# A slot-to-token map from one-hot matmuls, a gather by token, and expert results added into x's rows in memory

### Which function is being tuned?

```python
h = _layernorm(x) * (1 + cb) + sb
x = x + gb * _L0_ffn_ref(h, Wr, W1, W2, W3)     # gb: one row for each of the 4 batches
...
def _L0_ffn_ref(x, Wr, W1, W2, W3):             # 8 experts, 2 of them for each token, hidden size 384
    gate_logits = xf @ Wr
    w, idx = jax.lax.top_k(gate_logits, 2)
    w = jax.nn.softmax(w, axis=-1)
    comb = jnp.sum(w[:, :, None] * jax.nn.one_hot(idx, 8), axis=1)
    h = jnp.einsum('nc,ech->neh', xf, W1)
    g = jnp.einsum('nc,ech->neh', xf, W3)
    y = jnp.einsum('neh,ehc->nec', jax.nn.silu(h) * g, W2)
    return jnp.einsum('nec,ne->nc', y, comb)
```

### What was edited?

The route no longer scatters rows. It stores the normalised rows by token in memory, and beside each row four numbers (token, two numbers for the weight, first expert). The slot of each copy is split into a tile and a lane; VectorE builds one-hot rows of both, GpSimd multiplies the tile's by the token number, and 64 matmuls, accumulated in one bank, give for each slot the token it holds. The first experts gather their tiles from the rows by token with indirect DMAs on GpSimd. VectorE scales each result by weight and gate row (ScalarE copied it before), and GpSimd adds it with an indirect DMA into the token's row of x in memory; each add waits until the one before it has landed. The scan phase stores x there, and no longer fills the slots of the first experts with zeros. Attention loads x from memory and takes its statistics; the fetches and the weighting are gone.

```diff
             def fill(c, g):
...
+                first_row = c * (FILL1 * P) + g * 2 * P
+                part = d["slots1"][first_row:first_row + 2 * P, :].rearrange("(a p) e -> p a e", p=P)
+                sp.dma_start(part, zeros_over(2, ROW)).then_inc(S["filled"], 16)
+
+            def store_x(c):
+                sp.wait_ge(S["out_added"], (c + 1) * 2)
+                rows = d["sums0"][c * CH:(c + 1) * CH, :].rearrange("(j p) e -> p j e", p=P)
+                sp.dma_start(rows, sh.x[:, c * CT:(c + 1) * CT]).then_inc(sh.x_stored, 16)
...
+                    if i % 2 and i // 2 < FILL1 // 2:
                         fill(c, i // 2)
+                    if c and i == GC - 3:
+                        store_x(c - 1)
...
-                    sp.dma_start(h_rows[:, bass.ds(b * TPB + th * CT, CT), :], row8[:, th * CT:(th + 1) * CT, :]).then_inc(rows_copied[th], 16)
+                    rows = d["rows0"][bass.ds(b * T + th * CH, CH), 0:E].rearrange("(j p) e -> p j e", p=P)
+                    sp.dma_start(rows, row8[:, th * CT:(th + 1) * CT, :]).then_inc(rows_copied[th], 16)
...
+            sp.wait_ge(meta_ready, 1)
+            with nc.allow_non_contiguous_dma(reason="four numbers a row"):
+                sp.dma_start(d["rows0"][:, E:].rearrange("(t p) c -> p t c", p=P), meta[:]).then_inc(meta_stored, 16)
+            for th in range(CPB):
+                sp.wait_ge(rows_copied[th], 16 * B + 1)
+            sp.wait_ge(meta_stored, 16)
...
-            pool.wait_ge(slots_ready, 1)
-            for th in range(CPB):
-                pool.wait_ge(rows_copied[th], 16 * B + 1)
-
-            for i in range(TILES):
-                for k in range(2):
-                    nc.gpsimd.indirect_dma_start(out=d["slots0"], out_offset=bass.IndirectOffsetOnAxis(ap=sh.slot_of[:, k, i:i + 1], axis=0),
-                                                 in_=h_rows[:, i, :], in_offset=None).then_inc(scattered, 16)
-            pool.wait_ge(scattered, 2 * TILES * 16)
...
+
+            of_token = lambda b: token[:, b * TPB:(b + 1) * TPB].rearrange("p (k t o) -> p k t o", k=1, o=1).broadcast_to([P, 2, TPB, TILES0])
+            for b in range(B):
+                pool.wait_ge(block_hot, b + 1)
+                nc.gpsimd.tensor_tensor(hot_block[:, b % 2], hot_block[:, b % 2], of_token(b), ALU.mult).then_inc(block_set, 1)
...
+            for b in range(B):
+                pe.wait_ge(lane_hot, b + 1)
+                pe.wait_ge(block_set, b + 1)
+                for k in range(2):
+                    for j in range(TPB):
+                        last = nc.tensor.matmul(held_ps[:], hot_lane[:, b % 2, k, j, :], hot_block[:, b % 2, k, j, :],
+                                                start=(b == 0 and k == 0 and j == 0), stop=(b == B - 1 and k == 1 and j == TPB - 1))
+                last.then_inc(held_done, 1)
 
...
+            link(nc.vector.tensor_copy(meta[:, :, 0], token[:]))
+            dve.wait_ge(exp_ready, 1)
+            link(nc.vector.tensor_scalar(wsum[:], sh.weight[:, 1], 1.0, None, ALU.add))
+            link(nc.vector.reciprocal(sh.weight[:, 0], wsum[:]))
+            link(nc.vector.tensor_tensor(meta[:, :, 2], sh.weight[:, 1], sh.weight[:, 0], ALU.mult))
+            nc.vector.tensor_tensor(meta[:, :, 1], sh.weight[:, 0], meta[:, :, 2], ALU.subtract).then_inc(meta_ready, 1)
...
-            nc.vector.tensor_copy(sh.slot_of[:], slot[:]).then_inc(slots_ready, 1)
-            dve.wait_ge(exp_ready, 1)
-            link(nc.vector.tensor_scalar(wsum[:], sh.weight[:, 1], 1.0, None, ALU.add))
-            link(nc.vector.reciprocal(sh.weight[:, 0], wsum[:]))
-            link(nc.vector.tensor_tensor(sh.weight[:, 1], sh.weight[:, 1], sh.weight[:, 0], ALU.mult))
-
+            link(nc.vector.tensor_copy(slot_i[:], slot[:]))
+            link(nc.vector.tensor_scalar(slot_i[:], slot_i[:], 7, None, ALU.arith_shift_right))
+            link(nc.vector.tensor_copy(block_of[:], slot_i[:]))
+            link(nc.vector.scalar_tensor_tensor(out=lane_of[:], in0=block_of[:], scalar=float(-P), in1=slot[:], op0=ALU.mult, op1=ALU.add))
+            wide = lambda a, b, n: a[:, :, b * TPB:(b + 1) * TPB].rearrange("p k (t o) -> p k t o", o=1).broadcast_to([P, 2, TPB, n])
+            every = lambda a, n: a[:].rearrange("p (k t o) -> p k t o", k=1, t=1).broadcast_to([P, 2, TPB, n])
+            for b in range(B):
+                if b >= 2:
+                    dve.wait_ge(held_done, b - 1)
+                nc.vector.tensor_tensor(hot_block[:, b % 2], wide(block_of, b, TILES0), every(block_at, TILES0), ALU.is_equal).then_inc(block_hot, 1)
+                nc.vector.tensor_tensor(hot_lane[:, b % 2], wide(lane_of, b, P), every(lane, P), ALU.is_equal).then_inc(lane_hot, 1)
+            dve.wait_ge(held_done, B)
+            link(nc.vector.tensor_scalar(sh.gather_i[:], held_ps[:], -1.0, 0.0, ALU.add, ALU.max))
+            link(nc.vector.tensor_copy(held[:], held_ps[:]))
+            link(nc.vector.tensor_scalar(empty[:], held[:], 0.0, None, ALU.is_equal))
+            link(nc.vector.scalar_tensor_tensor(out=empty[:], in0=empty[:], scalar=spare[:, 0:1], in1=held[:], op0=ALU.mult, op1=ALU.add))
+            link(nc.vector.tensor_scalar(sh.add_i[:], empty[:], -1.0, None, ALU.add))
+            for b in range(1, B):
+                link(nc.vector.tensor_scalar(sh.later[:, b - 1], held[:], float(b * T), None, ALU.is_gt))
...
-            def load(j, r):
-                if not early(j, U):
-                    sp.wait_ge(x_turned, j - U + 1)
-                sp.dma_start(xs[:, r], d["slots0"][bass.ds(j * P, P), :]).then_inc(x_in[r], 16)
-
-            def store(j, r):
-                sp.wait_ge(y_copied, j + 1)
-                sp.dma_start(d["outs0"][bass.ds(j * P, P), :], ys[:, r]).then_inc(y_out[r], 16)
-
...
+        @block.gpsimd
+        def _(pool):
+            def gather(j):
+                if j >= U:
+                    pool.wait_ge(x_turned, j - U + 1)
+                    pool.wait_ge(weight_chain, 2 * (j - U + 1))
+                nc.gpsimd.indirect_dma_start(out=xs[:, j % U, :], out_offset=None, in_=d["rows0"],
+                                             in_offset=bass.IndirectOffsetOnAxis(ap=sh.gather_i[:, j:j + 1], axis=0)).then_inc(x_in[j % U], 16)
+
+            def add(j):
+                pool.wait_ge(y_copied, j + 1)
+                if j:
+                    pool.wait_ge(added, j * 16)
+                nc.gpsimd.indirect_dma_start(out=d["sums0"], out_offset=bass.IndirectOffsetOnAxis(ap=sh.add_i[:, j:j + 1], axis=0),
+                                             in_=ys[:, j % U, :], in_offset=None, compute_op=ALU.add).then_inc(added, 16)
+
+            AHEAD, BEHIND = 3, 3
+            for j in range(AHEAD):
+                gather(j)
+            pool.wait_ge(sh.x_stored, 16 * B * CPB)
+            for j in range(TILES0 + BEHIND):
+                if j + AHEAD < TILES0:
+                    gather(j + AHEAD)
+                if j >= BEHIND:
+                    add(j - BEHIND)
+            pool.wait_ge(added, TILES0 * 16)
...
-            def copy_y(j, r, q):
-                act.wait_ge(y_done, j + 1)
-                if not early(j, U):
-                    act.wait_ge(y_out[r], q * 16 + 1)
-                nc.scalar.copy(ys[:, r], y_ps[:]).then_inc(y_copied, 1)
...
+            def read_weight(j, r, q):
+                dve.wait_ge(x_in[r], q * 16 + 16)
+                if not early(j, U):
+                    dve.wait_ge(y_copied, j - U + 1)
+                at = weight[:, r:r + 1]
+                nc.vector.scalar_tensor_tensor(out=at, in0=xs[:, r, E + 3:E + 4], scalar=sh.owner[:, bass.ds(j, 1)], in1=xs[:, r, E + 1:E + 2],
+                                               op0=ALU.is_equal, op1=ALU.mult).then_inc(weight_chain, 1)
+                dve.wait_ge(weight_chain, j * 2 + 1)
+                nc.vector.tensor_tensor(at, at, xs[:, r, E + 2:E + 3], ALU.add).then_inc(weight_chain, 1)
+
+            def gate_rows(j, r):
+                for b in range(1, B):
+                    before = sh.mods[:, 2, 0, :] if b == 1 else gate_row[:, r, :]
+                    if b > 1:
+                        dve.wait_ge(gate_chain, j * (B - 1) + b - 1)
+                    nc.vector.scalar_tensor_tensor(out=gate_row[:, r, :], in0=sh.mods[:, 1, b, :], scalar=sh.later[:, b - 1, bass.ds(j, 1)], in1=before,
+                                                   op0=ALU.mult, op1=ALU.add).then_inc(gate_chain, 1)
+
+            def scale_y(j, r):
+                dve.wait_ge(y_done, j + 1)
+                dve.wait_ge(gate_chain, (j + 1) * (B - 1))
+                dve.wait_ge(weight_chain, (j + 1) * 2)
+                if not early(j, U):
+                    dve.wait_ge(added, (j - U + 1) * 16)
+                nc.vector.scalar_tensor_tensor(out=ys[:, r], in0=y_ps[:], scalar=weight[:, r:r + 1], in1=gate_row[:, r, :],
+                                               op0=ALU.mult, op1=ALU.mult).then_inc(y_copied, 1)
+
             def body(j, r, q):
```

(152 more changed lines are left out.)

4 lines of the change are left out of this document (removed).

### What does the profiler show before the change?

The page is one execution under the profiler, slowest core; times in us unless marked ns, Lnnn a source line. Parts: engine busy times, 40 slices in busy tenths (PEclk is TensorE's granted clock), DMA queues, the critical chain, the costliest instruction groups (busy, mean ns, idle before and its releaser), DMA issues. The chain is left out here.

```text
span 3117.0 us, 37717 instructions
## 1 busy us (share of the span) xinstructions
PE 2633.4 (84%) x11376; PEld 1725.6 (55%) x11377; DVE 2089.7 (67%) x4427; ACT 1157.2 (37%) x2271; POOL 1148.6 (37%) x494
## 2 busy tenths in 40 slices
PE   6788888888877508999399999999999999929998
PEld 3233333343333505777267767766777777727776
DVE  4999999999998501222377758784777577535554
ACT  4556566656643202222133413341344143201111
POOL 1798898898896160000210001020102000224444
PEclk8899999999998558999699999999999999959999
DMA  4455555654553522111300000010000000024553
GB/s 152 170 165 166 181 171 153 188 174 150 188 182 108 208 95 88 59 60 57 114 21 8 1 18 18 1 35 22 15 1 28 14 1 1 28 97 110 130 129 69
DMA packets 148491, 278.70 MB, mean 89 GB/s; under 512 B 16060, under 2 KB 101868, under 8 KB 147692
## 3 DMA queue, kind: packets, MB, share of 16 engines
q1 hardware_dynamic: 127052, 238.85, 24.0%
q0 software_dynamic: 20736, 35.80, 5.1%
q10 hardware_dynamic: 544, 2.10, 0.2%
HBM read 210.03 MB, written 62.47 MB: 87 GB/s over the span
## 5 line engine op out<-in xcount | busy, mean ns | idle before, releaser
L678 POOL TENSOR_TENSOR dbx<-u,b_all 128x2048 f32<-128x2048 f32 x128 | 578.3, 4532 | 105.5 <-DVE u L752 51.6
L418 PE MATMUL y_ps<-hc,ident 128*128 128x512 f32 x768 | 403.7, 642 | 119.8 <-DVE hc L832 118.9
L571 ACT ACTIVATE da_ps<-delta,a_neg 128x512 f32<-128x512 f32 x512 | 346.2, 688 | 322.8 <-DVE hc L832 316.9
L1577 POOL DMA_INDIRECT at_y<-outs,slot_of x64 | 63.0, 984 | 820.3 <-DVE x L1862 457.9
L1822 ACT COPY at_pt<-at_pt_ps 128x512 f32<-128x512 f32 (+3 forms) x384 | 171.3, 481 | 505.5 <-PE at_pt_ps L1712 504.1
L418 PEld LDWEIGHTS y_ps<-hc,ident 128*128 128x128 f32 x768 | 139.4, 198 | 346.8 <-DVE hc L832 250.9
L1608 POOL DMA_INDIRECT slots<-at_r_rows,slot_of x64 | 64.3, 1004 | 672.9 <-DVE slot_of L1960 654.6
L1724 PE MATMUL at_o_ps<-at_pt,at_v 128*128 128x128 f32 x2304 | 299.9, 276 | 2.9 <-DVE at_attn L2034 2.9
L1701 PE MATMUL at_s_ps<-at_qk 128*128 128x512 f32 (+3 forms) x768 | 292.4, 491 | 5.0 <-DVE at_v L2010 3.1
L1724 PEld LDWEIGHTS at_o_ps<-at_pt,at_v 128*128 128x128 f32 x2304 | 277.5, 192 | 11.6 <-issue 11.3
L1812 ACT ACTIVATE at_probs<-at_s_ps,at_small 128x128 f32<-128x128 f32 (+7 forms) x256 | 191.5, 748 | 232.6 <-DVE at_small L2021 232.4
(11 more groups left out here) (291 smaller groups left out, 4659.3 us busy)
## 6 DMA issues: line engine op xcount, KB each, us to landing
b_all<-bc_rows SPq DMA_DIRECT2D x128, 512.0 KB, 4.6
c_all<-bc_rows SPq DMA_DIRECT2D x128, 512.0 KB, 5.2
e_w<-L_ffn_w SPq DMA_DIRECT2D x32, 512.0 KB, 5.3
slots<-zeros SPq DMA_DIRECT2D x40, 260.0 KB, 6.1
e_xs<-slots SPq DMA_DIRECT2D x16, 650.0 KB, 7.2
slots<-zeros SPq DMA_DIRECT2D x24, 384.0 KB, 6.3
w<-L_ffn_W SPq DMA_DIRECT2D x24, 384.0 KB, 8.9
e_xs<-slots SPq DMA_DIRECT2D x72, 128.0 KB, 2.0
```

Source lines behind the costliest of these rows:

```text
L418: mm = nc.tensor.matmul(y_ps[par][:], sh.ident[:], hc[:, at % RING_H, :], start=False, stop=last)
L571: nc.scalar.activation(da_ps[s % RING_DA][:], delta[:, c % 2, m, :], ACT.Exp, scale=sh.a_neg[:, m, n:n + 1]).then_inc(S["da_ready"], 1)
L678: nc.gpsimd.tensor_tensor(dbx[:, at % RING_DBX], pair, rows, ALU.mult).then_inc(S["dbx_ready"], 1)
```

### What were the times without the change?

| what | value |
|---|---|
| time, median of 3 (lowest to highest) | 3121.29 us (3119.28 to 3121.49) |
| the profiled execution: own time, span | 3119.1 us, 3117.0 us |
| busy over the span: TensorE, VectorE, ScalarE, GpSimd | 84%, 67%, 37%, 37% |
| first route, from its 64 scatters on: 1080 to 1166 us | TensorE busy 0.00 us, VectorE 0.52, GpSimd 62.16 |
| first experts in full run: 1240 to 1500 us | TensorE busy 260.00 us, VectorE 59.31, ScalarE 71.99, granted clock 1.00 |
| entry of attention: 1500 to 1545 us | TensorE busy 4.81 us, VectorE 18.75 |
| attention: 1545 to 1900 us | TensorE busy 336.98 of 355 us |
| issue to landing, median: indirect scatter of the route, indirect fetch of attention, load of a tile, store of a tile | 2.4, 2.8, 2.0, 1.7 us |
| VectorE, 128x256 TENSOR_TENSOR in the route | 0.42 us |
| TensorE, 128x128 MATMUL of the route's turns, at granted clock 0.50 | three in 0.85 us to six in 1.52 us |

### Faster or slower?

The kernel now needs 2.2% less time.

The kernel after takes 3050.85 us (median of 4, 3049.30 to 3051.78) against 3120.28 us (median of 4, 3116.09 to 3121.49): ratio 0.9779, 95% interval 0.9762 to 0.9796, 69.4 us faster. The profiled execution has a span of 3049.5 us against 3117.0.

A forecast was written before the change was run, and what follows sets the result against it. Phases run one after another, so each change counts in full; TensorE bounds expert tiles and attention. Route -55, attention's entry -20, last adds +5 and a few us of lost pace gave 3050 us, between 3026 and 3094.

The forecast's parts named there:

- Route, 55 us less: Between slots and first expert matmul: 81 us of scatters replaced by the one-hot map, first gather costing about the first load.
- The map was put at 22 us: In the route: comparisons, product, 16 matmuls of about 4 us for each of four batches, and some ten small VectorE operations.
- The two comparisons were put at 3.3 us: In the route, each batch: VectorE's 1152 and 2048 elements a lane, sized from 0.42 us for 256 elements.
- Expert tiles, the same pace: First experts, 72 tiles: TensorE keeps 4.47 us each, GpSimd's and VectorE's added work fits, perhaps 0.1 us a tile lost.
- 5 us of serial adds at the end: End of the first experts' tiles: the last serial adds into x cost 5 us.
- The way to the other side, an add of 6 us: Expert tiles: adds landing after 6 us, each awaiting the last, cost 110 us, time about 3160; chance of slower 0.11.
- Entry of attention, 20 us less: Before attention's first normalised row: combining goes, loading x and eight statistics end with the modulation rows, about 20 us earlier.
- In attention the removed weighting is worth little: During attention: TensorE is the limit, so removing the weighting gains little; no size given.

### Why was the prediction right?

The forecast was 3050 us and 3050.85 was measured, against 3120.28 before. The main cause is the one it named: the 64 scatters, 80.9 us in which GpSimd worked almost alone, gave way to a map built in 36.2 us. With the one-hot map and the gather by token alone, results handled as before, the kernel took 3060.08 us, 58.6 less than before, 56.4 of it between the choice of experts and the first expert matmul. That the total came out within 1 us is luck: several terms of the sum were mis-sized, and their errors cancelled. The sum itself was rounded, too: 55 and 20 less and 5 more make 3051.3 from the 3121.3 it began with, before any lost pace.

- **Route, 55 us less: 55.1 measured, by two errors.** The map was put at 22 us, with 16 matmuls in some 4 us a batch. They took 27.55 us in all, 6.9 a batch: each of the 64 calls runs as two records of 0.215 us, at granted clock 0.50 (1.2 GHz), so the map saved 44.7 us (80.9 - 36.2) where 59 were forecast. What made up for it is the way from there to the first expert matmul, assumed unchanged: from the start of the last scatter it was 19.5 us, from the route's last operation it is 9.1, another 10.4 saved. Of these, 6.6 lie at the change of phase: 7.7 us from the end of the last scatter's issue to the next phase's first load, against 1.1 from the last index. The two comparisons were put at 3.3 us by a row of 0.42 us for 256 elements, which gives 5.25 for their 3200; they took 3.6 (1.36 + 2.28) where nothing held them up.
- **Expert tiles, the same pace: right for two thirds of the stage.** TensorE's pace of 4.42 us a tile held until the adds had fallen behind. The 5.7 us lost are 0.08 a tile, near the 0.1 allowed for, but not for the engines' work. VectorE's longer work, 3.4 us a tile, did not slow the pace: in a run with the same work on VectorE and two chains of adds in place of one, the pace of before held to the end.
- **5 us of serial adds at the end: 19 measured. This is the term that failed.** The prediction had no row for an add's landing. The trace after has it: 3.8 us from issue to landing, and 4.6 us on average from one add to the next (71 steps from 1139.87 to 1467.31 us), a little more than TensorE's 4.42. So the chain falls behind, holds up seven of the last 25 tiles (by which way stays open) and leaves three adds to issue after the last result is scaled: the last goes out 13.2 us after that scaling starts. With odd tiles adding to a second array (whose part is missing from x) the kernel took 3034.25 us, 16.6 less than the kernel after, and attention started 14.0 us earlier. Not all of the 19 is the chain: with two chains 10.4 us still pass from the last result to attention, against 3.6 before, for the last add's landing and the change of phase.
- **The way to the other side, an add of 6 us: right in kind.** The prediction's rival was that an add takes 6 us to land and sets the pace. The chain did become the longer one, but by 0.2 us a tile, not by 1.5.
- **Entry of attention, 20 us less: 20.6.** As forecast, the first row waited for the modulation rows at the end, not for x. It came 27.3 us earlier, counted from attention's first instruction, but TensorE's first turn stands 7.9 us behind it where it stood 1.2: by the timeline it was released by the load of the output weights, issued behind x and the modulation rows. That wait is new; taking it away was not tried.
- **In attention the removed weighting is worth little: wrong, 16.8 us.** The step was "TensorE is the limit". It is busy for 97% of attention (1128.0 of 1166.4 us), but the idle rest fell from 49.7 to 38.4 us, 9.8 of it in waits for pieces of q and k that VectorE takes out of their bank, between its other instructions (11.2 us before, 1.4 after). With the four operations a tile put back and nothing fetched, the kernel took 3068.49 us, 17.6 more, those waits were 10.1 us again, and attention was as long as before, 1183.2 us.

So adding into x's rows in memory wins 20.6 us at attention's entry and 16.8 in attention, and pays 5.7 in the expert tiles and 19.2 at their end, of which two chains in place of one gave back 4.1 and 12.4. With 1.3 us more of route and 2.2 more of the second experts than in the run with the map and the gather alone (the 2.2 not explained), 9.2 us are left of it by the medians. The Trainium skill, in "DMA: Bandwidth & Descriptors", section "Rules for kernel authors", tells why such a chain stands there: an accumulating DMA reads its destination and writes it later, so another write of the same bytes in between is lost, and one waits for the earlier DMA's semaphore. No run here shows such a loss.

### What carries over to other kernels?

Price a chain of DMAs that wait for each other by the step from one issue to the next (here 4.6 us, though an add lands 3.8 us after its issue), and set that beside the pace of the engine that bounds the stage: 4.6 against 4.42 us a tile cost 16.6 us, most of it after the stage's last result. A long run of small indirect DMAs on an otherwise idle core was worth replacing by arithmetic here, even at half clock: 36.2 us for 80.9. And a busy share near 100% does not say that the work of a second engine is free: compare stretches that hold it with one that doesn't, as the four batches here.

### What did the runs show of the hardware that was not expected?

GpSimd's product and VectorE's comparisons took turns. The timeline of the kernel after, first batches of the map:

```profile
1078.28 1.36 DVE L1135 TENSOR_TENSOR rt_hot_block<-rt_block_of,rt_block_at 128x1152 f32<-128x1152 f32 x1
1079.56 2.28 DVE L1136 TENSOR_TENSOR rt_hot_lane<-rt_lane_of,rt_lane 128x2048 f32<-128x2048 f32 x1
1079.72 4.09 POOL L998 TENSOR_TENSOR rt_hot_block<-rt_hot_block,rt_token 128x1152 f32<-128x1152 f32 x1 [64.20 <-DVE rt_hot_block L1135]
1081.76 3.27 DVE L1135 TENSOR_TENSOR rt_hot_block<-rt_block_of,rt_block_at 128x1152 f32<-128x1152 f32 x1
```

The comparison of 1.36 us is recorded with 3.27 when it starts during the product, and ends 1.2 us after the product does. All four products start beside a comparison of 2.28 us and take 4.09 to 4.10. The Trainium skill, "SBUF — State Buffer", section "SBUF: two separate sides", says that the two engines share a port pair as an exclusive lock when VectorE has two inputs in SBUF and GpSimd reads SBUF; the trace agrees, with 3.27 beside 1.36.

An indirect add costs GpSimd 1.6 us of issue against 1.0 for a gather of rows of much the same size, and lands 3.8 us after its issue against 2.8.

In these runs the phase after one whose last DMA is an indirect one starts late. Attention's first instruction comes some 5.8 us after the last add has landed (1467.31 + 3.8 to 1476.93), and 5.9 us with two chains (1453.28 + 3.8 to 1462.94). Behind the 64 scatters of the kernel before it was 6.3 (1160.54 + 2.4 to 1169.22). Where SyncE's stores were the last, 3.5 to 3.6 us pass in all from the start of the last copy. What fills that time was not tried.
